# A gated cross-attention and quantised feed-forward layer: Wv transposed bank by bank, two value images and one load moved

## The diff under test

Three things are moved. The transposes of Wv wait for each bank of the queries of chunk 0 in turn (`q_lo` at least kb + 1) and no longer for all four at the start. The value images of batches 2 and 3 leave the place ahead of chunk 1's turn on TensorE and go behind its second and third score halves. The load of x for chunk 3 goes from ahead of the two transposes of chunk 0's last P tile (j = 3) to behind them, and its wait for `set_ev` is dropped. The programs of ScalarE, VectorE and GpSimd stay as they are.

```diff
--- before.py
+++ after.py
@@ -385,14 +385,13 @@
                     sp.wait_ge(o_mm, 4 * c)
                     load_v(c // CB)
                 for j in range(4):
-                    if c == 0 and j == 3:
-                        sp.wait_ge(set_ev, 25)
-                        load_x(3)
                     transpose_p(c, j, 0)
                     transpose_p(c, j, 1)
                     if j == 0 and c % CB == CB - 1 and c < CH - 1:
                         sp.wait_ge(s_mm, 8 * c + 8)
                         load_k(c // CB + 1)
+                if c == 0:
+                    load_x(3)
                 if 1 <= c <= IB:
                     transpose_gate_up(c - 1)
 
@@ -619,8 +618,10 @@
                 wait(pe, set_ev, n - 3)
                 return work[:, n % 4, :]
 
-            def transposed(src, rows, blocks):
+            def transposed(src, rows, blocks, freed=None):
                 for kb in range(DB):
+                    if freed is not None:
+                        pe.wait_ge(freed, kb + 1)
                     psum = take()
                     for m in range(blocks):
                         last = nc.tensor.transpose(psum[:, m * rows:(m + 1) * rows],
@@ -643,8 +644,7 @@
 
             def value_weights():
                 pe.wait_ge(wv_in, 16)
-                pe.wait_ge(q_lo, DB)
-                transposed(swv, P, DB)
+                transposed(swv, P, DB, freed=q_lo)
 
             def value_images(b, first=0, last=DB):
                 pe.wait_ge(band_made, 1)
@@ -803,7 +803,11 @@
             def turn(c):
                 scores(c, 0)
                 scores(c, 1)
+                if c == 1:
+                    value_images(2)
                 scores(c, 2)
+                if c == 1:
+                    value_images(3)
                 values(c - 1, 0)
                 scores(c, 3)
                 scores(c, 4)
@@ -866,8 +870,7 @@
             queries(1, 0, DB)
             value_images(0, 2, DB)
             queries(1, DB)
-            for b in range(1, B):
-                value_images(b)
+            value_images(1)
             for c in range(1, CH - 1):
                 turn(c)
             last_turn(CH - 1)
```

## The computation

```python
def reference(x, ctx, mask, g_xattn, g_ffn, wq, bq, wk, bk, wv, bv, wo, bo, clip_x, clip_down, w_gate, w_up, w_down):
    # cross-attention
    query = split_heads(layernorm(x) @ wq.T + bq)
    key, value = split_heads(ctx @ wk.T + bk), split_heads(ctx @ wv.T + bv)
    scores = where(mask == 0, -1e9, einsum('bhqd,bhkd->bhqk', query, key) / sqrt(32))
    a = merge_heads(einsum('bhqk,bhkd->bhqd', softmax(scores), value))
    x = x + tanh(g_xattn[0]) * (a @ wo.T + bo)
    # feed-forward with fake-quantised activations (one scale per tensor) and weights (one per row)
    xq = act_fake_quant(layernorm(x), clip_x)
    gate, up = xq @ weight_fake_quant(w_gate).T, xq @ weight_fake_quant(w_up).T
    h = act_fake_quant(silu(gate) * up, clip_down)
    return x + tanh(g_ffn[0]) * (h @ weight_fake_quant(w_down).T)
```

## Baseline

| what | value |
|---|---|
| median of 3 runs | 1168.89 us (1168.51 to 1171.17) |
| profiled execution: time, span | 1176.16 us, 1174.3 us |
| TensorE busy | 1094.3 us, 93% of the span |
| VectorE, ScalarE, GpSimd busy | 76%, 64%, 46% |
| mean granted TensorE clock | 0.982 |
| DMA, mean over the span | 169 GB/s |

### Its profile

One profiled execution on the slowest core, in us unless ns is written; L12 is line 12 of the kernel. 1 busy time (PEld: TensorE's weight loads), 2 busy tenths in 40 slices (PEclk: granted clock), 3 DMA queues, 4 the chain that ended last, 5 costly groups with the idle time before them and its releaser, 6 DMA issues. The chain is left out here.

```text
span 1174.3 us, 17549 instructions
## 1 busy us (share of the span) xinstructions
PE 1094.3 (93%) x6430; PEld 546.7 (47%) x6473; DVE 894.7 (76%) x1319; ACT 751.0 (64%) x1185; POOL 535.6 (46%) x414
## 2 busy tenths in 40 slices
PE   5998999999999999999999869999999999799997
PEld 4554555545554455455544434444444444344443
DVE  5785787778887887877878668888888888665664
ACT  4666778887878787887775535564444444555551
POOL 2066887779777887788778600000000000022232
PEclk9998999999999999999999979999999999899999
DMA  8025646765667556665545547997778221699997
GB/s 308 23 45 141 128 120 154 184 153 119 152 155 184 125 133 150 171 141 124 131 91 120 126 148 201 308 249 257 212 252 241 59 68 19 275 295 311 311 255 109
DMA packets 248767, 198.16 MB, mean 169 GB/s; under 512 B 225640, under 2 KB 226153, under 8 KB 237290
## 3 DMA queue, kind: packets, MB, share of 16 engines
q1 hardware_dynamic: 242154, 180.26, 55.2%
q0 software_dynamic: 4752, 16.78, 7.8%
q10 hardware_dynamic: 1776, 0.01, 0.1%
HBM read 78.63 MB, written 64.25 MB: 122 GB/s over the span
## 5 line engine op out<-in xcount | busy, mean ns | idle before, releaser
L895 PE MATMUL work<-xqT,W_T 128*128 128x512 bf16 x1002 | 233.0, 381 | 6.1 <-DVE hs L1677 3.7
L930 PE MATMUL work<-Wd_T,hq 128*128 128x512 bf16 x690 | 154.0, 383 | 7.2 <-DVE hq L1726 6.4
L895 PEld LDWEIGHTS work<-xqT,W_T 128*128 128x128 bf16 x1024 | 97.9, 98 | 133.7 <-issue 11.4
L526 POOL TENSOR_TENSOR Pl<-Pr,Ph 128x1232 f16<-128x1232 f32 x64 | 155.0, 2431 | 5.5 <-ACT Ph L1003 5.5
L1236 ACT ACTIVATE sil<-work,wsc 128x512 f32<-128x512 f32 x128 | 87.8, 686 | 97.7 <-PE work L895 95.2
L587 POOL PARTITION_ALL_REDUCE gmr<-gm x1 | 0.4, 352 | 323.6 <-DVE gm L1708 323.6
L519 POOL TENSOR_TENSOR Pr<-Pr,r 128x1232 f32<-128x1232 f32 x64 | 143.9, 2249 | 5.0
L1677 DVE SCALAR_TENSOR_TENSOR hs<-work,wsc,sil 128x512 f32<-128x512 f32 x128 | 95.5, 746 | 44.4 <-ACT sil L1236 44.4
L1393 DVE TENSOR_REDUCE mx<-score 128x8 f32<-128x616 f32 x128 | 101.1, 790 | 35.3 <-PE score L743 35.3
L512 POOL TENSOR_TENSOR fd<-Pr 128x624 f32<-128x624 f32 x45 | 68.2, 1515 | 97.0 <-ACT Pr L995 97.0
L930 PEld LDWEIGHTS work<-Wd_T,hq 128*128 128x128 bf16 x704 | 69.4, 99 | 91.9 <-issue 10.7
(11 more groups left out here) (219 smaller groups left out, 2208.5 us busy)
## 6 DMA issues: line engine op xcount, KB each, us to landing
h_dram<-hs SPq DMA_DIRECT2D x20, 1408.0 KB, 7.8
hl<-h_dram SPq DMA_DIRECT2D x15, 1408.0 KB, 12.1
xs<-in_x SPq DMA_DIRECT2D x16, 1024.0 KB, 4.8
out_x<-xs SPq DMA_DIRECT2D x16, 1024.0 KB, 5.8
x<-out_x SPq DMA_DIRECT2D x16, 1024.0 KB, 11.2
out_x<-y POOLq DMA_DIRECT2D x16, 512.0 KB, 12.2
out_x<-y_more POOLq DMA_DIRECT2D x15, 512.0 KB, 12.1
hl_more<-h_dram SPq DMA_DIRECT2D x5, 1408.0 KB, 11.2
```

The costliest lines, as they stand in the source:

```text
L526: nc.gpsimd.tensor_tensor(by_head(Pl[:, n, :H * KEYS], KEYS), by_head(Pr[:, j, :]), by_head(Ph[:, n, :H * KEYS], KEYS), ALU.subtract).then ...
L895: last = nc.tensor.matmul(psum, W_T[:, k, kb, it * P:(it + 1) * P], xqT[:, half, kb, :], start=(kb == 0), stop=(kb == DB - 1))
L930: last = nc.tensor.matmul(work[:, 2 * half + s, :], hq[:, half, it, s * P:(s + 1) * P], Wd_T[:, it, :], start=(it == 0), stop=(it == IB - 1))
```

## Expected

TensorE was taken to bound the whole kernel (93% of the span). Wv's 2.6 us and the load's 3.9 us summed to 6.5 us off 1168.89, about 1162.5 us, range 1158 to 1166.5.

## Measured

| | before | changed |
|---|---|---|
| median | 1171.80 us (1168.38 to 1180.94, 22 runs) | 1168.51 us (1166.62 to 1171.76, 22 runs) |
| profiled execution: time, span | 1176.16 us, 1174.3 us | 1167.25 us, 1165.5 us |
| mean granted clock, profiled execution | 0.982 | 0.989 |

The account below looks back on a forecast made before the run.

Parts of the forecast that it names:

- both terms: TensorE's opening: Wv's transposes bank by bank, 2.6 us, and the load behind chunk 0's last P tile, 3.9 us.
- way to a slower end: Values of chunk 0 start no earlier than 102.68 us, gaps lower TensorE's clock twice more, 1.5 us each: 1172 us; slower 0.05.
- the sum: Wv's 2.6 us plus the load's 3.9 us: 6.5 us off 1168.89 us.
- Wv bank by bank: Opening: four transposes remain after VectorE ends, TensorE goes on near 44.4 us instead of 47.3; counted as 2.6 us.
- The load behind the last P tile: Chunk 0's last P tile: transpose issued about 0.8 us earlier, landing 3.1 us sooner; 3.9 us.
- It passes on in full: Chunk 0's last P tile: VectorE's 6.93 us of idleness shows others starved, so the 3.9 us passes on in full.
- the images for neutral: Moved value images let chunk 1's scores start before them, so TensorE's own work keeps the last microsecond; alone adds little.

## Review

### Why the prediction was wrong

The direction was right and the size wrong: 6.5 us were forecast and 3.3 us measured, and the range ended at 1166.5 us, below the measured 1168.51.

**The main cause of the gain**, as far as the runs tell it, is the load of x moved behind chunk 0's last P tile: with this alone the kernel measured 0.9971 of before (0.9953 to 0.9988), the whole change 0.9974. In its trace the values of chunk 0 follow the scores at once, where a trace of before with the same opening shows TensorE waiting 2.88 us. Wv alone gave 0.9983 (0.9968 to 0.9999), and the moved images alone cost, 1.0017 (1.0003 to 1.0032). The product of the three is 0.9971. That the load is worth more than Wv isn't shown: their intervals overlap, and their medians are 1169.87 and 1169.72 us.

**The step that failed first: both terms were priced from one profiled execution, as if its durations were those of the order of the work.** That execution took 1176.16 us, against a median of 1171.80 us of 22 runs. The transposes of Wv were read as 3.60 us there, and the contrast with Wo's 2.09 was put down to their place, though the forecast itself took the same 1.5 us for a fall of the clock in its way to a slower end. In a second trace of the very same kernel they take 1.94 us; the rest had been TensorE's clock at its lower level of 1.2 GHz (granted 0.61 from 44 to 48 us, against 1.00). The second trace reaches the first transpose of a gate and up weight block (a landmark behind the opening, called the first weight transpose below) 5.97 us sooner than the first, three quarters of the 7.79 us by which the changed kernel seemed ahead. The base was off as well: 1168.89 us was the median of three runs, and 22 gave 1171.80.

Against the execution that it was read from, the sum came true: the values of chunk 0 start at 96.03 instead of 102.68 us, 6.65 us sooner. That was luck in part, as 4.2 us of it were there already at the P tile before the last one and only 2.5 came with the load, where 2.6 and 3.9 were forecast. The second trace, at 1170.69 us, lies 2.65 us below the median of its 12 runs, so it isn't typical either. And the low clock on Wv was no rarity: of four traces with Wv at its old place, three have it (3.60, 3.60 and 3.43 us).

Against the second trace each term can be sized, and they close:

- Wv bank by bank: forecast 2.6 us (the two times given for it, 47.3 and 44.4 us, are 2.9 apart). The start of x's transposes moves from 72.47 to 71.31 us, 1.2 us; beside the three traces with the low clock on Wv (74.16 to 74.36 us) it is about 3 us. In the trace with Wv alone changed, the gain was gone before the values of chunk 0, which started at 99.38 instead of 99.53 us: x's transposes ran at the lower clock there, 3.52 us instead of 1.94. (With Wv alone the time fell by 0.17%, 2 us, with an interval of 0.1 to 3.7 us.)
- The load behind the last P tile: forecast 3.9 us. The values of chunk 0 start at 96.03 instead of 99.53 us, 3.5 us sooner, of which 1.4 were there at the P tile before (issued at 88.09 instead of 89.49 us): 2.1 us. The earlier issue brought 0.6 us, where 0.8 were forecast. The time from issue to landing shrank from 6.2 to 4.7 us, not to the 3.4 us of the other P tiles. With the load moved and the images left in place it took 3.5 us, in the trace with the load alone and in the one with Wv as well; so the last 1.2 us go with the moved images, and by what way was not looked into.
- "It passes on in full": it did not. The gain of 3.5 us at the start of these values is 1.8 us when their first half is done (99.77 against 101.58), for that half took 3.74 us instead of 2.05, and 1.8 us it is at the first weight transpose (134.24 against 136.06).

**The step that was missing** is that third one. Moving the images out from before the scores brings the scores forward while the values still wait for the P tile, so TensorE's spare time gathers in one gap: 3.92 us in both traces of the changed kernel, 6.26 us with the images alone moved. Behind the gap the clock is at its lower level for the first half of the values, and 1.7 us are lost. The Trainium skill, "TensorE: Matmul & The Clock Gate", section "HAM oscillation — how this bites in real kernels", describes the same thing: a wait for a transfer lets the clock fall, and the burst behind it runs at half rate, costing half of its slowed time. The trace agrees: a granted clock of 0.57 from 96 to 100 us is 3.4 us at the lower level, half of that is 1.7, and 1.7 were lost. The forecast named such a fall only as the way to a slower end, and took the images for neutral.

**Why the medians still differ by more than 1.8 us.** Executions differ in how often the clock falls. Of 35 runs of before, 11 had a mean granted clock of 0.988 or more, with a median of 1169.28 us, and 22 had 0.985 or less (1173.33 us). Of 34 runs of the changed kernel 16 had 0.988 or more (1167.55 us) and only 5 had 0.985 or less. Among the runs with the higher clock the gain is thus 1.7 us; the rest goes with fewer runs at a low clock. Not all of that low clock sits in the opening: the second trace of before and the first of the changed kernel are 1.8 us apart at the first weight transpose and still 1.7 at 681 us, but 3.1 at 691 us, where the low clock lasted longer before (granted 0.89 from 660 to 720 us, against 0.91). The second trace of the changed kernel has 0.89 there as well, and its span, 1169.8 us, is longer than the 1168.9 of the second trace of before. Why the clock falls in one execution and not in the next wasn't found.

The share of the images in the whole change isn't settled either: without them the other two parts measured 0.9972 (0.9960 to 0.9985), the same within the interval. In the one trace of that kernel the clock fell earlier, during the scores, and these ended 1.8 us after the P tile had landed. The first weight transpose came 1.2 us sooner (133.04 against 134.24 us), but the lead was lost when the values of chunk 2 waited 1.98 us for a late P tile: the third weight transpose came at 212.25 against 209.97 us.

### What to carry to other kernels

Before a term is read from a profile, set the profiled execution's own time beside the median of many: where it lies 4 us above, some of the durations in it come from stretches of low clock, and the granted clock of each stretch shows which. A second trace shows what repeats, and it can lie off the median as well. A transfer that nobody needs soon goes behind the one that an engine waits for, since that took away TensorE's wait by itself. Moving TensorE's work forward past nothing but a wait makes the wait longer, and the engine may come out of it at a lower clock: the moved images alone made the kernel 0.17% slower.

### What the runs showed of the hardware

A gap of 2.3 us ahead of Wv's transposes was followed by the lower clock in three executions (3.43 to 3.60 us for 16 transposes) and by the full clock in one (1.94 us), with the same order of work up to there and the same idle time. Two gaps of about 1 us, with less than a microsecond of small matmuls between, were followed by a clock of 0.53 from 90 to 96 us in the second trace of before, and the gap of 3.92 us by 0.57 from 96 to 100 us in the changed kernel's. A load of 1 MB ahead in the queue held the last P tile's landing at 6.1 to 6.5 us, in four traces; with the load behind, it landed after 4.7 us in both traces of the changed kernel and after 3.5 us in both traces where the images stayed in place. Where that difference comes from was not looked into.
